# A four-layer graph network on one core: scan results and a digit row placed in PSUM, masks made by ScalarE, look-ups in pairs

**Trace summary.** One profiled execution on the slowest core, in us unless ns is written; L12 is line 12 of the kernel. 1 busy time (PEld: TensorE's weight loads), 2 busy tenths in 40 slices (PEclk: granted clock), 3 DMA queues, 4 the chain that ended last, 5 costly groups with the idle time before them and its releaser, 6 DMA issues. The chain is left out here.

```text
span 16587.6 us, 97960 instructions
## 1 busy us (share of the span) xinstructions
PE 3852.7 (23%) x21926; PEld 2977.5 (18%) x21926; DVE 9987.8 (60%) x15135; ACT 4885.9 (29%) x4591; POOL 11956.4 (72%) x12292
## 2 busy tenths in 40 slices
PE   2333357777412111111111111111111111100000
PEld 1222246666401000000000111111100000100000
DVE  7777787777573333322222477777465555577877
ACT  1111112222102222223333244443133333244442
POOL 6777757777627777767777677776777777677776
PEclk7555578888755555555555555555555555555555
DMA  2222222222262222212222243443223222344443
GB/s 85 65 59 59 59 86 79 76 73 79 94 248 56 59 59 59 64 51 59 64 59 60 67 133 128 130 133 112 59 82 83 80 80 77 104 158 154 159 160 110
DMA packets 573888, 1516.80 MB, mean 91 GB/s; under 512 B 266952, under 2 KB 267485, under 8 KB 530066
## 3 DMA queue, kind: packets, MB, share of 16 engines
q1 hardware_dynamic: 179342, 1028.88, 16.9%
q0 software_dynamic: 392160, 467.91, 12.9%
q10 hardware_dynamic: 2068, 16.12, 0.2%
HBM read 714.46 MB, written 803.57 MB: 92 GB/s over the span
## 5 line engine op out<-in xcount | busy, mean ns | idle before, releaser
L927 POOL DMA_INDIRECT rows<-tab,idx x4992 | 4867.3, 975 | 1583.9 <-issue 1520.4
L574 POOL DMA_INDIRECT moved_rows<-recs,sidx x1664 | 1724.8, 1037 | 544.1 <-issue 506.9
L1812 POOL DMA_INDIRECT rows<-tab,idx x1664 | 1580.7, 950 | 535.2 <-issue 506.8
L927 POOL DMA_INDIRECT rows<-in_x,idx x1664 | 1588.1, 954 | 511.1 <-issue 506.8
L927 POOL DMA_INDIRECT rows<-sums,idx x1664 | 1570.0, 944 | 513.5 <-issue 506.8
L1410 DVE TENSOR_TENSOR_SCAN FB<-mask,FB 128x1430 f32<-128x1430 f32 x156 | 463.8, 3028 | 1835.0 <-ACT FB L1383 1835.0
L990 PE MATMUL dist_ps<-dist_w,a3T 65*128 65x512 f32 x416 | 392.8, 1100 | 4132.4 <-ACT a3T L1018 4106.6
L1057 DVE TENSOR_REDUCE small<-SQ 128x16 f32<-128x1024 f32 x156 | 191.1, 1225 | 1296.1 <-ACT SQ L1037 728.8
L990 PEld LDWEIGHTS dist_ps<-dist_w,a3T 65*128 65x128 f32 x416 | 122.2, 324 | 4273.1 <-issue 4060.4
L1383 ACT ACTIVATE FB<-rows 128x4096 f32<-128x4096 f32 x52 | 371.2, 7138 | 1345.6 <-DMA rows<-tab,idx 752.7
L1823 PE MATMUL lg<-bd_fcr,attrT 128*128 128x128 f32 x1664 | 339.9, 395 | 1726.7 <-DVE lx L1893 1715.0
(11 more groups left out here) (464 smaller groups left out, 18853.4 us busy)
## 6 DMA issues: line engine op xcount, KB each, us to landing
sums<-DN SPq DMA_DIRECT2D x128, 1664.0 KB, 6.6
rows<-tab,idx POOLq DMA_INDIRECT x6656
spread<-zeros SPq DMA_DIRECT2D x52, 1040.0 KB
own<-spread SPq DMA_DIRECT2D x26, 2080.0 KB
sums<-rows SPq DMA_DIRECT2D x26, 2048.0 KB, 6.6
dists<-Y SPq DMA_DIRECT2D x104, 512.0 KB, 2.7
recs<-sums SPq DMA_DIRECT2D x26, 2048.0 KB, 13.0
sums<-OUT SPq DMA_DIRECT2D x26, 2048.0 KB
```

Of the source, the lines that this page charges most:

```text
L574: pool.indirect_dma_start(moved_rows if fill else rec, bass.IndirectOffsetOnAxis(ap=idx[b][:, j:j + 1], axis=0), recs[b][:, j, :], None).t ...
L927: pool.indirect_dma_start(rows[b][:, j, :], None, table, bass.IndirectOffsetOnAxis(ap=idx[b][:, j:j + 1], axis=0)).then_inc(rows_in[b], 16)
L1812: pool.indirect_dma_start(rows[b][:, j, :], None, table, bass.IndirectOffsetOnAxis(ap=idx[b][:, j:j + 1], axis=0)).then_inc(rows_in[b], 16)
```

**Timings so far.**

- time, median of 3 runs: 16588.69 us (16588.64 to 16592.46)
- the profiled execution's own time: 16589.27 us
- its span: 16587.6 us
- GpSimd (POOL) busy: 11956.4 us, 72%
- VectorE (DVE) busy: 9987.8 us, 60%
- ScalarE (ACT) busy: 4885.9 us, 29%
- TensorE (PE) busy: 3852.7 us, 23%
- mean granted TensorE clock: 0.572 of full speed

**Task.**

```python
x = _layernorm(x + L0(x, edges))   # two hypergraph convolutions: segment sums by dst, then by src
x = _layernorm(x + L1(x, edge_attr_64, src, dst))   # segment softmax by dst
x = _layernorm(x + L2(x, edges, edge_weight, edge_weight_n2))
x = _layernorm(x + L3(src, dst, x, edge_attr_3))

def L2(h, edge_index, adj_v, deg_v, W, b, deg_coeff, coeff_param, scale_param):
    Wh = h @ W + b
    row, col = edge_index
    sc = softplus(deg_coeff[0] * deg_v + deg_coeff[1])
    dot = sum(Wh[row] * Wh[col], axis=-1)
    sim = dot / maximum(norm(Wh[row]) * norm(Wh[col]), 1e-8)
    base = adj_v * sc * (row != col)
    prop_pos = segment_sum((base * relu(sim))[:, None] * Wh[col], row)
    prop_neg = segment_sum((base * -relu(-sim))[:, None] * Wh[col], row)
    ...
```

**Patch.** In the sort, `iota` becomes a row of 16-bit integers in PSUM. TensorE adds a matrix `barred` (0 or -1) ahead of the comparisons into `pE`, so that ScalarE's Relu gives the masked values, where VectorE multiplied by a mask; the comparison's operand becomes a bf16 copy of the turned one-hots (`ohTb`), which ScalarE makes beside the old fp32 one. The position look-up multiplies two columns in one instruction into `found`, and one reduction sums 16 columns.

In the similarity pass, the own rows' scans write to a PSUM tile `whole`, not back to `UB`. It holds 11 of the 65 features, so scans and product go in six runs, and both come behind the wait for the gathered rows. Where scans took 22 features at once they now take 11.

```diff
             same = [[alloc(c, f"same{z}{h}", [P, 3, P], BF16) for h in range(2)] for z in range(2)]
...
-            mask = alloc(c, "mask", [P, 3, P])
...
             place = alloc(c, "place", [P, HI])
-            junk = alloc(c, "junk", [P, HI])
+            found = alloc(c, "found", [P, T // 4, HI])
             pos = alloc(c, "pos", [P, T])
...
             pT = [ps(c, f"pT{z}", [P, 4, P], BF16) for z in range(2)]
             pE = [ps(c, f"pE{h}", [P, 3, P]) for h in range(2)]
             pV = [ps(c, f"pV{h}", [P, 2, P]) for h in range(2)]
...
             def zero(n):
@@ -546,11 +550,11 @@
             @block.gpsimd
             def _(pool):
...
+                    act.activation(ohTb[z][:, :, :], pT[z][:, :, :], ACT.Copy).then_inc(teb, 1)
                     act.activation(ohT[z][:, :, :], pT[z][:, :, :], ACT.Copy).then_inc(tev, 1)
+
+                def masks_(ch, g):
+                    for h in range(2):
+                        act.wait_ge(eqr, ch * NP2 + 2 * g + h + 1)
+                        if not (zero(ch) and g < 2):
+                            act.wait_ge(look, ch * NP2 + 2 * g + h - 3)
+                        act.activation(same[g % 2][h][:, :, :], pE[h][:, :, :], ACT.Relu).then_inc(msk, 1)
...
                     turned(ch, 0, 0)
+                    masks_(ch, 0)
...
                         for h in range(2):
                             act.wait_ge(placed, ch * NP2 + 2 * g + h + 2)
                             act.activation(place[:, :], pP[:, :], ACT.Copy).then_inc(pev, 1)
+                            if h == 0 and g + 1 < NGP:
+                                masks_(ch, g + 1)
...
-                link(dve.tensor_copy(iota[:, :], iota_i[:, :]))
+                link(dve.tensor_copy(iota_b[:, :], iota_i[:, :]))
+                link(dve.tensor_copy(iota_p, iota_b[:, :].bitcast(I32)))
...
+                link(dve.tensor_scalar(barred[:, :, :], barred[:, :, :], -1.0, None, ALU.add))
...
-                def masks_(ch, g):
-                    for h in range(2):
-                        dve.wait_ge(eqr, ch * NP2 + 2 * g + h + 1)
-                        if not (zero(ch) and g < 2):
-                            dve.wait_ge(look, ch * NP2 + 2 * g + h - 3)
-                        dve.tensor_tensor(same[g % 2][h][:, :, :], pE[h][:, :, :], mask[:, :, :], ALU.mult).then_inc(msk, 1)
-
                 def ranks(ch, g, h, b):
-                    dve.wait_ge(look, ch * NP2 + 2 * g + h + 1)
-                    for k in range(2):
-                        t = 4 * g + 2 * h + k
-                        if not (zero(ch) and t == 0):
-                            dve.wait_ge(rk, ch * T + t)
-                        dve.tensor_tensor_reduce(out=junk[:, :], in0=pV[h][:, k, 0:HI], in1=ohh[b][:, t, :], scale=1.0, scalar=0.0,
-                                                 op0=ALU.mult, op1=ALU.add, accum_out=pos[:, t:t + 1]).then_inc(rk, 1)
+                    n, t = ch * NP2 + 2 * g + h, 4 * g + 2 * h
+                    dve.wait_ge(look, n + 1)
+                    dve.tensor_tensor(found[:, t % 16:t % 16 + 2, :], pV[h][:, :, 0:HI], ohh[b][:, t:t + 2, :], ALU.mult).then_inc(rk, 1)
 
...
-                    masks_(ch, 0)
                     for g in range(NGP):
                         ranks(ch, g, 0, b)
-                        if g + 1 < NGP:
-                            masks_(ch, g + 1)
...
-                            dve.wait_ge(rk, ch * T + (n + 1) * 16)
+                            dve.wait_ge(rk, ch * NP2 + (n + 1) * 8)
+                            dve.reduce_sum(pos[:, 16 * n:16 * n + 16], found[:, :, :], axis=AX.X).then_inc(summed, 1)
+                            dve.wait_ge(summed, ch * 4 + n + 1)
...
-                    pe.wait_ge(tev, ch * NGP + g + 1)
-                    o = ohT[g % 2]
+                    pe.wait_ge(teb, ch * NGP + g + 1)
+                    o = ohTb[g % 2]
                     for h in range(2):
                         if not (zero(ch) and g == 0):
                             pe.wait_ge(msk, ch * NP2 + 2 * g + h - 1)
+                        pe.matmul(pE[h].rearrange("p a e -> p (a e)"), identb[:, :], barred.rearrange("p a e -> p (a e)"),
+                                  start=True, stop=False, skip_group_check=True)
                         pe.matmul(pE[h][:, 0:2, :].rearrange("p a e -> p (a e)"), o[:, 2 * h, :],
-                                  o[:, 2 * h:2 * h + 2, :].rearrange("p a e -> p (a e)"), start=True, stop=True)
+                                  o[:, 2 * h:2 * h + 2, :].rearrange("p a e -> p (a e)"), start=False, stop=False, skip_group_check=True)
                         pe.matmul(pE[h][:, 2, :], o[:, 2 * h + 1, :], o[:, 2 * h + 1, :],
-                                  start=True, stop=True).then_inc(eqr, 1)
+                                  start=False, stop=True, skip_group_check=True).then_inc(eqr, 1)
...
                     n = ch * NP2 + 2 * g + h
                     o, s, t = ohT[g % 2], same[g % 2][h], 4 * g + 2 * h
+                    pe.wait_ge(tev, ch * NGP + g + 1)
                     pe.wait_ge(msk, n + 1)
                     pe.wait_ge(pev, n + 1)
                     if not (zero(ch) and g == 0):
-                        pe.wait_ge(rk, 2 * n - 2)
+                        pe.wait_ge(rk, n - 1)
...
-        W_, TB, FM = F + 1, T + 1, 22
+        W_, TB, FM = F + 1, T + 1, 11
         runs = lambda w: [(f, min(f + FM, w)) for f in range(0, w, FM)]
+        NR = len(runs(W_))
...
@@ -2286,10 +2296,11 @@
             tmp = alloc(c, "tmp", [P, T, F])
             UB, MB = alloc(c, "UB", [P, W_, TB]), alloc(c, "MB", [P, F, TB])
             dot, nn, b2 = (alloc(c, f"s{n}", [P, T]) for n in range(3))
-            mask, pa, gains = ps(c, "mask", [P, FM, TB]), ps(c, "pa", [P, P]), ps(c, "gains", [P, 4, F])
-            small = ps(c, "small", [P, DW + T])
-            ss, a = small[:, 0:DW], small[:, DW:DW + T]
-            UB_flat, MB_flat, mask_flat = (t.rearrange("p f t -> p (f t)") for t in (UB, MB, mask))
+            mask, whole, pa = ps(c, "mask", [P, FM, TB]), ps(c, "whole", [P, FM, TB]), ps(c, "pa", [P, P])
+            various = ps(c, "various", [P, 4 * F + DW + T])
+            gains = various[:, 0:4 * F].rearrange("p (n f) -> p n f", f=F)
+            ss, a = various[:, 4 * F:4 * F + DW], various[:, 4 * F + DW:4 * F + DW + T]
+            UB_flat, MB_flat, mask_flat, whole_flat = (t.rearrange("p f t -> p (f t)") for t in (UB, MB, mask, whole))
...
-                    dve.wait_ge(own_kept, ch + 1)
-                    for f0, f1 in runs(W_):
-                        x = UB_flat[:, f0 * TB:f1 * TB]
-                        t = dve.tensor_tensor_scan(x, mask_flat[:, 0:(f1 - f0) * TB], x, 0.0, ALU.mult, ALU.add)
-                    t.then_inc(filled, 1)
-                    dve.wait_ge(filled, ch + 1)
-                    dve.tensor_copy(UB[:, :, 0], UB[:, :, T]).then_inc(own_kept, 1)
-                    u, g = by_edge(UB[:, :, 1:TB]), rows[b]
+                    dve.wait_ge(own_kept, ch * NR + 1)
                     dve.wait_ge(rows_in[b], (i + 1) * 16 * T)
                     dve.wait_ge(base_in_[b], (i + 1) * 16)
                     if not first:
                         dve.wait_ge(stored, ch * 16)
+                    g = rows[b]
                     n = [0]
 
                     def link(ins):
                         n[0] += 1
                         ins.then_inc(steps, 1)
                         dve.wait_ge(steps, ch * NS + n[0])
-                    link(dve.tensor_tensor(tmp[:, :, :], u[:, :, 0:F], g[:, :, 0:F], ALU.mult))
+                    for f0, f1 in runs(W_):
+                        w = (f1 - f0) * TB
+                        link(dve.tensor_tensor_scan(whole_flat[:, 0:w], mask_flat[:, 0:w], UB_flat[:, f0 * TB:f1 * TB], 0.0,
+                                                    ALU.mult, ALU.add))
+                        dve.tensor_copy(UB[:, f0:f1, 0], whole[:, 0:f1 - f0, T]).then_inc(own_kept, 1)
+                        if f1 > F:
+                            dve.tensor_tensor(nn[:, :], whole[:, F - f0, 1:TB], g[:, :, F], ALU.mult).then_inc(filled, 1)
+                        last_f = min(f1, F)
+                        link(dve.tensor_tensor(tmp[:, :, f0:last_f], by_edge(whole[:, 0:last_f - f0, 1:TB]), g[:, :, f0:last_f], ALU.mult))
                     link(dve.reduce_sum(dot[:, :], tmp[:, :, :], axis=AX.X))
-                    link(dve.tensor_tensor(nn[:, :], u[:, :, F], g[:, :, F], ALU.mult))
```

More of the change, by code:

```diff
@@ L470, in sort_edges @@
             "consts", "started", "columns", "packed", "digits", "onehots", "idx"))
-        tr, tev, eqr, msk, look, placed, pev, rk = (q(n) for n in (
-            "turned", "turned_copied", "same", "masked", "looked_up", "placed", "place_copied", "ranked"))
+        summed = q("summed")
+        tr, tev, teb, eqr, msk, look, placed, pev, rk = (q(n) for n in (
```

(26 more changed lines are left out.)

**Predicted.** The prediction took GpSimd's string of DMAs to bound both phases: 16,589 less 158 (similarity pass) and 113 (sort), plus 12 at the pass's end, gives 16,330 us, range 16,290 to 16,430.

**After the run.** Faster: a run takes 1.6% less time than it did.

| | before | after |
|---|---|---|
| time, median | 16588.67 us (4 runs, 16587.58 to 16592.46) | 16345.23 us (4 runs, 16328.52 to 16359.53) |
| profiled execution, its span | 16587.6 us | 16330.6 us |
| GpSimd busy | 11956.4 us | 11692.9 us |
| VectorE busy | 9987.8 us | 9555.9 us |
| ScalarE busy | 4885.9 us | 5448.4 us |

The kernel is 1.56% faster (ratio 0.9844, 95% interval 0.9831 to 0.9857). In the two profiled executions it is 257.0 us faster.

What follows compares the result with a forecast made beforehand.

Steps and rivals of the forecast that it cites:

- GpSimd sets the pace in both phases: Similarity pass and sort: gathers wait only for their issue, scatters 37 us in 2,232 us; only shortening GpSimd's DMA string counts.
- The similarity pass gains 6.08 us in each of 26 chunks, 158 us: Similarity pass: with one product operand in PSUM, the 7.02 us gather takes 0.94 us, saving 158 us over 26 chunks.
- It pays 12 us at its end, for the scans that move behind the last gather: Similarity pass's end: a single cost of 9 us for moved scans and about 3 us more of small links.
- VectorE's wait of 18 us a chunk covers the moved scans and leaves a few us: Similarity pass: VectorE's wait for gathered rows, some 18 us a chunk, covers the moved scans, leaving a few us after the gain.
- The sort gains 113 us, the scatters' mean over their median: Sort: 1,664 scatters lose 0.068 us each once the one-hots' digit row is in PSUM; positions must come every 81 us a chunk.
- The way to slower: Sort bound by TensorE, ScalarE, TensorE at over 97 us a chunk, costing 285 us: 16,728 us; chance of slower 0.04.

**Why the prediction was right.**

Forecast: 16,330 us (16,290 to 16,430), faster. Measured: 16345.2 us, and 16332.4 us in the profiled run.

**Main cause.** GpSimd issues one indirect DMA after another in both phases and hardly waits for anybody, so its string of DMAs is the time. In these traces, when VectorE runs an instruction with two operands in SBUF, the indirect DMA that starts in it takes longer, until that instruction has ended. The change takes one operand of two such instructions to PSUM. In the sort that is the one-hots: with the digit row alone moved to PSUM, the kernel took 16480.9 us against 16591.9 us, the scatters' mean fell from 1,037 to 968 ns, and their time from 1724.8 to the 1611.6 us that the whole change has. With all of the change but the digit row, as integers in SBUF, the kernel took 16429.8 us, and scatters of up to 1,994 ns were back. In the similarity pass it is the product of own and gathered rows: the gather that met it took 7.02 us and takes 0.94 us now. With the scanned rows put back into SBUF, in the same six runs, gathers of 1.46 to 1.76 us returned and the kernel took 16439.5 us against 16345.2 us. An instruction's length alone does nothing: the product of the gathered rows with their weights, 7.42 us with one operand in PSUM, lets every gather pass in 0.96 us or less.

**GpSimd sets the pace in both phases.** Right. After the change the scatters wait 38 us for positions, nearly all ahead of the first, and the gathers wait for nothing but their issue.

**The similarity pass gains 6.08 us in each of 26 chunks, 158 us.** The mechanism was right, the count one too high. The last chunk's product runs behind the last gather and held up none, so 25 x 6.08 = 152 us. The trace bears this out: the 4,992 gathers of that line, which fetch for three passes, went from 4867.3 to 4714.8 us, 152.5 us less.

**It pays 12 us at its end, for the scans that move behind the last gather.** Mis-sized: 8.5 us (GpSimd's idle time behind its last gather went from 50.4 to 58.9 us). The scans that moved behind the rows cost 9.8 us, 5 x 1.65 + 1.52, and links and copies some more, but the product became shorter, from 7.44 us to 5 x 0.88 + 0.75 = 5.15 us, and that was not in the forecast. The two slips nearly cancel: 144 us measured for the pass, 146 us forecast.

**VectorE's wait of 18 us a chunk covers the moved scans and leaves a few us.** That there is room was right; the size was not. VectorE still waits 13.5 us a chunk after the change (323.0 us over 24 chunks). The forecast took the scans, some 9 us, off the wait as if they were new work. But VectorE had run them in every chunk before, ahead of the wait; moving them behind it leaves its work per chunk as it was. What shortens the wait is that the rows of a chunk come 6.08 us sooner, and the shorter product gives about 2 us back. The slip changed nothing in the time, as GpSimd sets the pace either way.

**The sort gains 113 us, the scatters' mean over their median.** Right, and so was the cause, the one-hots that read two SBUF tiles: 113.2 us between the last scatters of the two traces. What the forecast left open was whether positions would come every 81 us. They do. They even do with VectorE's old work: in the run with the digit row alone VectorE still had its masks (445 us) and single look-ups (425 us), and the scatters waited 39.3 us, no more. ScalarE's masks and the paired look-ups therefore bought no time here; they took about 320 us of busy time off VectorE between 2275 and 4300 us (1619.5 to 1298.7 us) and put 591 us on ScalarE (427.3 to 1018.0 us). Their one measured effect on the time shows when the digit row stays in SBUF: the scatters' stretch is 87 us and not 113.

**The way to slower** was a sort bound by the string of TensorE and ScalarE, at over 97 us a chunk. It did not come. TensorE's granted clock did fall, between 2275 and 4300 us from 0.85 to 0.77 of full speed (1 is 2.4 GHz, 0.5 is 1.2 GHz), with TensorE busy 1295.8 us where it was 1451.8 us. The positions still came in time: the scatters waited 38.2 us for them in all.

The Trainium skill, page "SBUF — State Buffer", section "Who interferes with whom", says that a VectorE instruction with two SBUF inputs contends with a GpSimd instruction that reads SBUF, because its second input comes through an interface that the two engines share, and that one with at most one SBUF input, outside the two-port modes, does not. By that rule the product and the one-hots hold GpSimd up, if an indirect DMA, whose row numbers (`idx`, `sidx`) lie in SBUF, counts as an instruction that reads SBUF, and scans with their mask in PSUM do not; the traces agree, with 7.02 and 0.94 us before, and 1.69 us in a product and 0.94 us in a scan with the scanned rows in SBUF. The same section reports a probe in which `tensor_tensor` did not stall a DMA, and puts that down, as inferred, to descriptor generation needing the write interface; for the indirect DMAs of this kernel the measurement says otherwise, with 7.02 us in place of 0.94 in a `tensor_tensor`. Which interface the held DMA waits for, no run here shows.

**What to carry to other kernels.**

Where GpSimd's indirect DMAs set the pace, look for single long ones, not at their mean: 25 gathers of 7.0 to 7.1 us among 1,664 of 0.94 were worth 152 us. Find the VectorE instruction with two SBUF operands that each of them starts in, and move one operand to PSUM, a small constant one first, which costs nothing but the space. Cutting the instruction short is the weaker remedy (about a third of the gain here), and making VectorE lighter without moving the operand gave back 26 of 113 us. An instruction of this kind that stays in the kernel makes the time depend on where in it the DMAs happen to start: in the untouched softmax that alone was 27 us between the runs of two kernels that have the same softmax.

**What the runs showed that was not expected.**

**Where a gather stands still.** It ends a nearly fixed time behind the instruction that holds it, 0.77 to 0.78 us in the similarity pass of the kernel before. In the kernel before, the product ran from 13054.11 for 7.45 us and the gather of 7.02 us ended at 13062.34, 0.78 us behind it. With the scanned rows in SBUF the product of 12750.61 ended at 12752.05 and the gather at 12752.82, 0.77 us behind; the next one ended 0.78 us behind (12755.28 and 12756.06). A free gather takes 0.944 us, so some 0.17 us of a held one seem to be over before it stands still, or to pass while it does. In the sort a scatter held by one one-hot ends 0.84 to 0.85 us behind it, and in the softmax of the second layer a gather 0.81 to 0.83 us behind the product. A gather that starts before the product isn't held: one that began at 13054.07, 0.04 us ahead of that first product, took 0.94 us, and so did the gather of each of 25 chunks that began between 0.18 us before and 0.01 us after the product's start (0.95 us at most).

So the sort's one-hots, 0.68 and 0.56 us, cost 0.27 us a pair and not their length: not every one meets a scatter's start (371 scatters start in one of 832), and the scatter is held only for what is left of the one-hot, less that head start. In the kernel before, a one-hot behind the first did not prolong the hold. In the run with the rest of the change and the digit row in SBUF it did so 13 times; what sets those apart is open.

**PSUM as a source made the strided product faster.** The same 128x704 product, which reads the scanned rows with a stride of 65 elements, took 880 ns from PSUM and 1,417 ns (median) from SBUF. It is not GpSimd that slows it: the last chunk's products of this shape, which no gather meets, took 1,407 to 1,437 ns too. The one-hots, with a digit row of 16-bit integers that is read in order, did not change with its place: 682 ns with it in SBUF, 677 ns in PSUM, and 683 ns in PSUM in the run with the digit row alone.

```profile
L659 DVE TENSOR_TENSOR ohl<-lo,iota x416: 678/682/740, 2232.0 to 4299.9; 128x512 bf16<-128x512 bf16 x139
```

```profile
L659 DVE TENSOR_TENSOR ohl<-lo,beside x416: 670/677/686, 2227.5 to 4206.9; 128x512 bf16<-128x512 bf16 x139
```

The first row is from the whole change with the digit row in SBUF, the second from the kernel after. The longest took 740 ns where the two engines can meet and 686 ns where they can't. VectorE can be the one that gives way: a gather that began 0.04 us into the softmax's product of two SBUF operands took 0.94 us, as a free one, and the product 1.13 us in place of 1.06.

**Runs of the same kernel 25 to 30 us apart.** With the similarity pass alone changed, a run of 16468.4 us had 27 us more than the kernel before in the gathers of the untouched softmax of the second layer (mean 966 ns against 950 ns). They come from a VectorE product of two SBUF operands there, 1.06 us long: 63 gathers started in it in either trace, 0.30 us in for 38.1 us of hold, against 0.81 us in for 10.5 us. With the digit row in SBUF, a run had 3 ns more in the median DMA of GpSimd. Differences of that size between two kernels of this kind need a look at GpSimd's rows before they are put down to a change.
